# Cross attention in a decoder layer: three of 13 mask additions of the second pair of heads go to GpSimd, mask tiles are turned into place, the projection goes tile by tile

### What does this kernel compute?

```python
x = x + _L0_attn_ref(_layernorm(x, axis=-1), L0_attn_Wk, L0_attn_Wq, L0_attn_Wv)
x = x + _L0_xattn_ref(ctx_1024, ctx_1024, _layernorm(x, axis=-1), mask_1x1xSxS2_fk1, ...)
x = x + _L0_ffn_ref(_layernorm(x, axis=-1), ...)

# _L0_xattn_ref, the stage that the change touches: 2048 queries, 1601 keys, 16 heads of 16
qh = _split_heads(q @ Wq + bq)
kh = _split_heads(k @ Wk + bk)
vh = _split_heads(v @ Wv + bv)
logits = jnp.einsum('bhqd,bhkd->bhqk', qh, kh) / jnp.sqrt(DEPTH)
logits = logits + mask * -1000000000.0
attn = jax.nn.softmax(logits, axis=-1)
out = jnp.einsum('bhqk,bhkd->bhqd', attn, vh)
out = out.transpose(0, 2, 1, 3).reshape(B, Sq, D_MODEL)
return out @ Wo + bo
```

### What was edited?

In chunks 1, 4 and 7 of a block (`lent`), ScalarE copies the scores of heads 2 and 3 as well, and GpSimd adds the mask to them in SBUF; VectorE does nothing there. This holds in 12 of the 16 blocks: not in the fourth head group of the first three query groups, nor in the last block. The mask tiles of the next query group were turned every third chunk into a staging tile, written to DRAM and read back during the fourth head group; now each is turned in the fourth head group, three chunks after its predecessor's last use, and ScalarE copies it straight into place. The projection of four tiles of 128 rows was one PSUM unit, one step; now it is four steps of one tile each, in four successive chunks, and the norm behind it follows three chunks later than before. The causal stage keeps two pieces of two tiles.

```diff
@@ -392,8 +391,9 @@
                 self.lead, self.lag = (2, 1) if causal_keys else (3, 2)
                 self.units, self.unit_banks = (3, 1) if causal_keys else (2, 2)
                 self.parts = 2 if causal_keys else 3
+                self.pieces_of = [(t, 1) for t in range(TQ)] if self.masked else [(0, 2), (2, 2)]
                 self.y_num = {"score": 1, "turn": 1, "shifts": GH // self.unit_banks, "heads": 1,
-                              "headsT": 2 // self.unit_banks, "project": 2 // self.unit_banks, "first_pair": 1}
+                              "headsT": 2 // self.unit_banks, "project": 1, "first_pair": 1}
                 self.keys_len = S if causal_keys else SC
...
@@ -479,8 +477,9 @@
             def turn_in(self, slot):
                 if self.masked and slot < KC - 2:
                     return slot + 2
-                if self.masked and slot >= KC and slot % 3 == 1 and (slot - KC) // 3 < KC * (NQB - 1):
-                    return KC + (slot - KC) // 3
+                n, kt = self.chunk(max(slot - 3, 0))
+                if self.masked and slot >= 3 and BLOCKS[n][1] == NG - 1 and BLOCKS[n][0] < NQB - 1:
+                    return KC * (BLOCKS[n][0] + 1) + kt
                 return None
 
...
+            def lent(self, slot):
+                if self.last_block(slot):
+                    return False
+                n, kt = self.chunk(slot)
+                return kt in (1, 4, 7) and (BLOCKS[n][1] < NG - 1 or BLOCKS[n][0] == NQB - 1)
+            def lent_before(self, slot):
+                return sum(self.lent(s) for s in range(slot))
...
-                for kind, late in (("headsT", 1), ("project", 2), ("norm", 4)):
+                steps = [("headsT", 1, None), ("norm", 7 if self.masked else 4, None)]
+                steps += [("project", 2 + p if self.masked else 2, p) for p in range(len(self.pieces_of))]
+                for kind, late, p in steps:
                     n = self.finished(slot, at + late)
                     if n is not None and n % NG == NG - 1:
-                        yield kind, n
+                        yield kind, n if p is None else (n, p)
...
@@ -597,16 +610,8 @@
...
-        turned_stage = causal[:, BANK:3 * BANK].bitcast(F32)
...
-            j = KC * (BLOCKS[n][0] - 1) + kt
-            if j < 0:
-                wait_freed(eng, B, "turn", kt)
-            else:
-                eng.wait_ge(B.turned_in[j % 2], 16 * (j // 2 + 1))
+            wait_freed(eng, B, "turn", KC * BLOCKS[n][0] + kt)
...
@@ -659,9 +664,12 @@
                     if slot and not st.masked:
                         pe.wait_ge(st.probs, 2 * (slot - 1) + what + 1)
                     elif what == 1 and slot:
-                        pe.wait_ge(st.dve_added, slot)
+                        if st.lent(slot - 1):
+                            pe.wait_ge(st.copied, 2 * slot + st.lent_before(slot - 1))
+                        else:
+                            pe.wait_ge(st.dve_added, slot - st.lent_before(slot))
                     elif what != 1 and (slot or what):
-                        pe.wait_ge(st.copied, 2 * slot + what // 2)
+                        pe.wait_ge(st.copied, 2 * slot + what // 2 + st.lent_before(slot))
...
@@ -726,16 +734,16 @@
                         if at == (st.unit_banks - 1) * BANK:
                             mm.then_inc(st.y_full, 1)
                 if kind == "project":
-                    wait_freed(pe, st, "headsT", what)
-                    for tq in range(TQ):
-                        at = tq % (2 * st.unit_banks) * D
-                        if at == 0:
-                            k = y_claim(pe, st, y)
+                    n, p = what
+                    wait_freed(pe, st, "headsT", n)
+                    k = y_claim(pe, st, y)
+                    first, tiles = st.pieces_of[p]
+                    for j in range(tiles):
+                        at = (first + j) * P
                         for b in range(2):
-                            mm = pe.matmul(y_bank(st, k)[:, at:at + D], st.headsT[:, b, tq * P:(tq + 1) * P],
+                            mm = pe.matmul(y_bank(st, k)[:, j * D:(j + 1) * D], st.headsT[:, b, at:at + P],
                                            w_sb[:, 3, b, :], start=b == 0, stop=b == 1)
-                        if at == (2 * st.unit_banks - 1) * D:
-                            mm.then_inc(st.y_full, 1)
+                    mm.then_inc(st.y_full, 1)
...
@@ -744,15 +752,14 @@
                     kt, rows = what % KC, st.rows(what % KC)
                     k = y_taken(act, st, y)
                     if what >= KC:
-                        if what > KC:
-                            act.wait_ge(st.turned_out, 16 * (what - KC))
-                        out = turned_stage
+                        last = st.first[NG * (what // KC) - 1] + kt
+                        act.wait_ge(st.dve_added, last + 1 - st.lent_before(last + 1))
+                        act.wait_ge(st.pool_added, last + 1 + st.lent_before(last + 1))
                     else:
                         act.wait_ge(part_last, N_CK + N_CQ)
-                        out = mask_turned(kt)
-                    act.activation(out[0:rows, :], y_bank(st, k)[0:rows, 0:QB], ACT.Copy)\
+                    act.activation(mask_turned(kt)[0:rows, :], y_bank(st, k)[0:rows, 0:QB], ACT.Copy)\
                        .then_inc(st.y_free[k % st.units], 1)
-                elif kind == "chunk" and (st.causal_keys or what != 1):
...
@@ -769,12 +776,14 @@
                     at, pair = what
                     n, kt = st.chunk(at)
                     out = st.probs_of[0:st.rows(kt), at % 4, 2 * pair:2 * pair + 2, :]
-                    if pair == 1:
-                        act.wait_ge(st.dve_added, at + 1)
+                    if pair == 1 and st.lent(at):
+                        act.wait_ge(st.pool_added, at + st.lent_before(at) + 1)
+                    elif pair == 1:
+                        act.wait_ge(st.dve_added, at + 1 - st.lent_before(at))
                     elif st.last_block(at):
                         wait_freed(act, st, "first_pair", at)
                     else:
-                        act.wait_ge(st.pool_added, at + 1)
+                        act.wait_ge(st.pool_added, at + 1 + st.lent_before(at + 1))
                     act.activation(out, out, ACT.Exp, scale=-1.0).then_inc(st.probs, 1)
...
@@ -832,7 +841,7 @@
                             dve.wait_ge(st.split, 4 * (n - 1))
                         dve.tensor_reduce(st.min[:, n % 2, :], st.part_min[:, n % 2, :, 0:len(st.pieces(n, tq))],
                                           AX.X, ALU.min).then_inc(st.min_ready, 1)
-                elif kind == "first_pair" or kind == "chunk" and st.masked and what == 1:
+                elif kind == "first_pair" or kind == "chunk" and st.masked and what == 1 and not st.lent(slot):
...
@@ -870,13 +879,17 @@
                     resid, ln = (x_sb, norms[N_BLOCK]) if st.masked else (h_sb, norms[N_EXPERTS])
                     if done == 0:
                         dve.wait_ge(bias_added, 1 if st.masked else 2)
-                    tiles = 2 * st.unit_banks
-                    for t in range(TQ * done, TQ * (done + 1), tiles):
-                        k = y_taken(dve, st, y)
-                        dve.tensor_tensor(resid[:, t:t + tiles, :],
-                                          y_bank(st, k).rearrange("p (t d) -> p t d", d=D),
-                                          resid[:, t:t + tiles, :], ALU.add).then_inc(st.y_free[k % st.units], 1)
-                    wait_freed(dve, st, "project", what)
+                    n, p = what
+                    first, tiles = st.pieces_of[p]
+                    t = TQ * done + first
+                    k = y_taken(dve, st, y)
+                    dve.tensor_tensor(resid[:, t:t + tiles, :],
+                                      y_bank(st, k)[:, 0:tiles * D].rearrange("p (t d) -> p t d", d=D),
+                                      resid[:, t:t + tiles, :], ALU.add).then_inc(st.y_free[k % st.units], 1)
+                    if p < len(st.pieces_of) - 1:
+                        continue
+                    for m in range(len(st.pieces_of)):
+                        wait_freed(dve, st, "project", (n, m))
...
@@ -959,12 +972,13 @@
                 pool.memset(empty_slot[:, 0:D], 0.0).then_inc(causal_ready, 1)
                 pool.memset(empty_slot[:, D:D + 1], NOWHERE).then_inc(causal_ready, 1)
             for slot, kind, what in st.program():
-                if kind == "chunk" and what == 2:
+                if kind == "chunk" and (what == 2 or st.masked and what == 1 and st.lent(slot)):
                     n, kt = st.chunk(slot)
                     rows = st.rows(kt)
-                    sums = st.probs_of[0:rows, slot % 4, 0:2, :]
+                    pair = slice(0, 2) if what == 2 else slice(2, 4)
+                    sums = st.probs_of[0:rows, slot % 4, pair, :]
                     mask_here(pool, n, kt)
```

(49 more changed lines are left out.)

### What does the profiler show before the change?

The page is one execution under the profiler, slowest core; times in us unless marked ns, Lnnn a source line. Parts: engine busy times, 40 slices in busy tenths (PEclk is TensorE's granted clock), DMA queues, the critical chain, the costliest instruction groups (busy, mean ns, idle before and its releaser), DMA issues. The chain is left out here.

```text
span 2119.6 us, 28434 instructions
## 1 busy us (share of the span) xinstructions
PE 1744.9 (82%) x9640; PEld 827.9 (39%) x9640; DVE 1396.8 (66%) x2926; ACT 1156.7 (55%) x1596; POOL 776.5 (37%) x518
## 2 busy tenths in 40 slices
PE   6889878885888888888888578999999996099994
PEld 4556622221232223222222344433333324078883
DVE  5233278894989998999998657888898843211113
ACT  2221124884878887888788235656656672022221
POOL 3056142663656665667664251111011000501110
PEclk9999967997999999999999889999999997599997
DMA  5966134457534363324220052111000002135554
GB/s 160 106 232 227 71 119 113 117 138 210 175 104 121 108 186 105 98 79 150 71 71 1 16 159 72 36 36 31 23 27 19 1 1 86 51 115 199 202 168 154
DMA packets 156134, 220.36 MB, mean 104 GB/s; under 512 B 16747, under 2 KB 118516, under 8 KB 156002
## 3 DMA queue, kind: packets, MB, share of 16 engines
q1 hardware_dynamic: 152930, 213.31, 34.4%
q0 software_dynamic: 3072, 5.40, 0.7%
HBM read 167.58 MB, written 53.76 MB: 104 GB/s over the span
## 5 line engine op out<-in xcount | busy, mean ns | idle before, releaser
L825 DVE CUSTOM_DVE_ANT_0 pS<-pS,k_mem 128x800 f32<-128x800 f32 (+1 forms) x512 | 499.8, 1007 | 88.6 <-PE pS L641 65.9
L778 ACT ACTIVATE probsT_mem<-probsT_mem 128x1024 f32<-128x1024 f32 (+1 forms) x416 | 435.8, 1051 | 10.6 <-DVE probsT_mem L848 7.8
L693 PE MATMUL pV<-probsT_mem,v_aug 128*17 128x512 f32 (+4 forms) x2944 | 369.2, 573 | 2.0 <-ACT probsT_mem L778 1.8
L641 PE MATMUL pS<-k_mem,qm_mem 115*128 115x512 bf16 (+2 forms) x1024 | 277.8, 355 | 108.2 <-DVE xnT L825 72.9
L767 ACT ACTIVATE probsT_mem<-pS 128x1024 f32<-128x1024 f32 (+3 forms) x320 | 273.1, 896 | 151.0 <-PE pS L667 80.5
L974 POOL TENSOR_TENSOR probsT_mem<-probsT_mem,x_mem 128x1024 f32<-128x1024 f32 x120 | 283.7, 2364 | 149.9 <-ACT probsT_mem L765 142.6
L765 ACT ACTIVATE probsT_mem<-pM 128x512 f32<-128x512 f32 (+1 forms) x390 | 232.3, 596 | 90.3 <-PE pM L667 77.5
L974 POOL TENSOR_TENSOR probsT_mem<-probsT_mem,xnT 128x1024 f32<-128x1024 f32 (+1 forms) x75 | 177.2, 2362 | 127.1 <-ACT probsT_mem L765 122.1
L641 PEld LDWEIGHTS pS<-k_mem,qm_mem 115*128 115x128 bf16 x1024 | 67.5, 99 | 376.2 <-DVE xnT L825 221.2
L828 DVE TENSOR_REDUCE x_mem<-pT 128x1 f32<-128x512 f32 x253 | 166.1, 682 | 23.2 <-PE pT L641 22.8
L667 PE MATMUL pS<-qm_mem,k_mem 115*128 115x512 bf16 (+3 forms) x640 | 176.7, 349 | 2.6 <-ACT probsT_mem L767 1.1
(11 more groups left out here) (226 smaller groups left out, 2552.5 us busy)
## 6 DMA issues: line engine op xcount, KB each, us to landing
k_mem<-in_L_ffn_fc_w SPq DMA_DIRECT2D x32, 1024.0 KB, 7.7
k_mem<-mask SPq DMA_DIRECT2D x64, 400.5 KB, 3.2
k_mem<-mask SPq DMA_DIRECT2D x64, 400.0 KB, 3.3
k_mem<-in_mask_1x1xSxS_fk SPq DMA_DIRECT2D x16, 800.5 KB, 4.5
mask<-k_mem SPq DMA_DIRECT2D x16, 800.5 KB, 4.0
xnT<-mask SPq DMA_DIRECT2D x48, 256.0 KB, 3.5
mask2T<-causal SPq DMA_DIRECT2D x36, 256.0 KB
qm_mem<-cq_parts SPq DMA_DIRECT2D x112, 64.0 KB, 3.1
```

Of the source, the lines that this page charges most:

```text
L641: mm = pe.matmul(y_bank(st, k)[:, at:end], st.q[0:CROWS, n % 3, r, tq * P:(tq + 1) * P], st.keys[0:CROWS, GH * g + r, start + at:start + e ...
L693: mm = pe.matmul(pV[r * OW:r * OW + VW, off:QB], v_aug[0:rows, kt, GH * g + r, :], st.probs_of[0:rows, what % 4, r, off:QB], start=kt == 0 ...
L778: act.activation(out, out, ACT.Exp, scale=-1.0).then_inc(st.probs, 1)
L825: dve.tensor_tensor_reduce(scores, scores, mask, 1.0, FAR, ALU.add, ALU.min, out)\
```

### What were the times without the change?

| | |
|---|---|
| time, median of 3 executions | 2121.42 us (2118.93 to 2121.65) |
| profiled execution | 2121.39 us, its span 2119.6 us |
| TensorE busy | 1744.9 us, 82% |
| VectorE busy | 1396.8 us, 66% |
| ScalarE busy | 1156.7 us, 55% |
| GpSimd busy | 776.5 us, 37% |

### What did the forecast say?

VectorE was taken to bound the cross attention: 24 us less from lending in 12 blocks, 6 more for turning in the fourth head group, 5 less from the projection, together 23 less, 2098 us, range 2078 to 2117.

### Faster or slower?

Slower: a run takes 1.2% more time than it did.

The changed kernel took 2146.18 us, median of 4 (2144.43 to 2148.16), against 2120.65 us before: ratio 1.012, 95% interval 1.0104 to 1.0135. It is slower by about 25 us; 2098 us had been forecast.

A forecast was written before the change was run, and what follows sets the result against it.

The forecast's parts named there:

- GpSimd's sums stay off the path, since they are wanted most of a chunk later.: Lent chunks, cross attention: GpSimd's added 2.36 us addition was to delay nothing, its sums being wanted most of a chunk later.
- the 40.5: Cross attention, block with three lent chunks: GpSimd's busy time was to rise from 33.4 to 40.5 us.
- its strongest to a slower end: Lent chunks: GpSimd's two additions, 4.7 us against 3.9, delay exponents, some 1 us each; 2135 us; slower given 0.10.
- VectorE bounds it: Cross attention: VectorE, busy 47.2 of 51.1 us, sets the pace; of 3.7 us saved, 2 come off in 12 blocks.
- The fourth head group at 2 us each more.: Three blocks of the fourth head group: 13 turns instead of 4.3, charged 2 us each, 6 us more.
- The round trip through DRAM that goes was under cover.: Mask tiles' way through DRAM: it was hidden behind other work, so no time was counted for its removal.
- The projection by tile, 5 us less.: Projection in pieces: most of VectorE's 14.9 us of waits in four places covered, against 0.5 us more each; 5 less.

### Why was the prediction wrong?

The forecast was 23 us faster; measured was 25 us slower. **The main cause is GpSimd's second addition.** With that addition alone cut from 2.36 to 0.32 us, everything else of the change in place, the kernel took 2108.3 us instead of 2146.2; with no chunk lent at all (no additions moved to GpSimd), 2117.2. A part of the loss comes by way of TensorE: right behind longer waits, its granted clock fell to the lower level in six short stretches of the profiled execution, and with nothing lent in none of these places.

- *"GpSimd's sums stay off the path, since they are wanted most of a chunk later."* This step failed. In a lent chunk (one of the 36 in which ScalarE copies the scores of heads 2 and 3 too and GpSimd adds the mask to them) ScalarE's copy (1.02 us), GpSimd's addition for heads 2 and 3 (2.36) and its ordinary one (2.37) stand in a row, 5.0 us on GpSimd, with a chunk 3.6 us long. ScalarE takes its steps in a fixed order and stood 0.60 and 1.08 us before the exponents; its copies for the next chunk came late, then TensorE's matmuls, then VectorE's scores. Those two waits are 1.7 us. Plain lent blocks took 51.1 to 51.3 us at the full clock against 47.3 without lending, so 1.3 us net for each lent chunk. GpSimd was busy only 40.5 of the 52.8 us of a lent block: the 40.5 was sized well, and the waits, which the sum put at nothing, were not. The prediction named this very way as its strongest to a slower end, at 1 us a lent chunk and 2135 us, and gave a slower end one chance in ten. In the three blocks with a projection, whose chunks are longer (54 to 57 us a block), lending changed the time by -0.6 to +0.7 us, which fits.
- *TensorE's clock*, which the prediction did not have. In blocks 5, 8, 9, 10, 13 and 14 of the changed kernel (counted from 0) the granted clock fell from 1.00 to 0.50 (1.2 GHz) for some 3 us each, right after TensorE had stood 1.2 to 1.5 us. Blocks 6 and 10 do the same work and took 51.08 us without and 52.55 with such a stretch. At 1.5 us each the six are about 9 of the 32.6 us by which lending lengthened blocks 1 to 15 (an estimate). It shows in single profiled executions; why block 10 had the stretch and block 6, with the same waits ahead of it, did not, stays open.
- Only moving ScalarE's exponents does not heal it: moving the first of the two gave nothing (2147.0 us), moving both gave 9 us (2137.6), most of it because four of the six stretches at the lower clock were gone, and TensorE then waited 32.6 us for the exponents in its turn (11.1 before). That it is the lateness of the sums and not GpSimd's load rests on the waits in the chain and on GpSimd standing idle for 12 of 52.8 us; no order that hides the chain, and so would show it, was run.
- *"VectorE bounds it"*, with 2 us of the 3.7 us that VectorE saves in a block coming off. Mis-sized, twice. By lending VectorE's busy time in a plain block fell by 2.25 us (45.83 to 43.58), not 3.7. And with VectorE's addition cut to 0.22 us in the same 36 chunks and nothing given to others, 14 us came off, 1.14 us in a plain block. VectorE was 97% busy, yet TensorE's order was nearly as tight: VectorE's waits for scores grew from 32 to 45 us. As a sum over the blocks of the stage, from nothing lent: relief of VectorE -13.3 us, then ScalarE's copy with a short GpSimd addition +6.2, then the full addition +39.7, some 7 of it by way of the clock; together the +32.6 us between nothing lent and the changed kernel in the profiled executions. Their medians differ by 29.
- *The fourth head group at 2 us each more.* Mis-sized. With nothing lent these blocks took 56.0 us against 47.3 to 50.4 before, 20.4 us more in three. But six blocks without a projection outside the fourth head group, five of which had shared the turning, took 19.1 us less, which the prediction did not count as time. Both together are 1.3 us more, where 6 had been forecast. A turned tile costs (56.0 - 47.33)/13 = 0.67 us in the fourth head group; spread, the 13 of blocks 5 to 7 cost (51.05 + 49.92 + 50.39 - 3 x 47.33)/13 = 0.72 us each.
- *"The round trip through DRAM that goes was under cover."* Wrong in one place: before, ScalarE stood 22.8 us in one block (block 2) until the staging tile had been written to DRAM. That write was issued 25 us after the tile was ready, since SyncE was first held 12.8 us issuing a fill of DRAM and 15.4 us issuing a load of weights. Of the 19.1 us that the six blocks took less, 7.8 are that block's. With the round trip put back it took 74.85 us again, against 66.88.
- *The projection by tile, 5 us less.* Not there. With nothing lent, the block where nothing else differs (block 12) took 54.18 us against 54.03 before. Blocks 4 and 8 took 3.9 and 3.0 us less, but four and five turned tiles had left them. Each piece costs 0.42 us, four 1.7 against one of 1.22, and VectorE's waits before them fell only from 14.9 to 9.3 us with nothing lent; that small units follow one another through a ring of two is a likely reason, not a tested one. In the tail, from the last copy of the stage to the start of the norm's statistics, it is 11.1 us against 9.3, but that does not compare the two forms: TensorE's mean granted clock there was 0.69 against 1.00, and the 16 matmuls of the projection took 5.26 us against 3.72.

The Trainium skill, "GPSIMD Engine Reference", section "Elementwise — side-by-side cycle accounting", gives a tensor_tensor addition on GpSimd as 1.96 times slower than on VectorE. The trace agrees: 2.36 us against 1.22, a factor of 1.94, with one of VectorE's inputs here in PSUM.

### What carries over to other kernels?

Where engines work through one fixed order with short queues, moving work to an idle engine has to be judged by latency as well as by load: add up the chain copy, addition, exponent for the one chunk, and hold it against the time until the next engine in order asks for the result. An engine that is 97% busy may still give back little more than a third of what is taken from it (1.14 of 3.0 us here), if the one that feeds it is about as tight. A cheap test before such a move is to shorten the instruction that would go and see what the time does. Before blocks are compared, look at the granted clock in each: one short stretch at half the clock was worth 1.5 us here, more than a whole lent chunk cost.

### What had not been expected of the hardware

TensorE's granted clock fell to 0.50 for some 3 us in six of the blocks in which additions had moved to GpSimd, each time right after TensorE had stood 1.2 to 1.5 us. In one of them eight matmuls then took 1.91 us in place of 1.05. In a block that does the same work it did not fall, though TensorE had stood 1.22 us at the same place.

GpSimd's addition took 2.36 us and VectorE's 1.22 us before and after, though GpSimd was busy 84.6 us longer; no slowing by one another shows in the durations. The Trainium skill, "SBUF — State Buffer", section "Who interferes with whom", has VectorE and GpSimd contend when a VectorE instruction with two SBUF inputs meets a GpSimd instruction that reads SBUF. Here VectorE's mask additions and reductions take one input from PSUM, so the trace is in keeping with that but doesn't test it.
